# U's input evicted by ScalarE in the first layer norm, the last outputs stored singly, and seven products for eight from U's block 2 in the second half

### What is the reference?

```python
xn = _layernorm(x)                              # 2048 x 1024 per core
x2 = _layernorm(xn) * gamma + beta              # input of the recurrent attention
q, k, v = heads(x2 @ Wq), heads(x2 @ Wk), heads(x2 @ Wv)
alpha = sigmoid(heads(x2 @ Wa + ba))
S_t = alpha_t * S_(t-1) + k_t v_t^T;  o_t = S_t^T q_t          # 8 heads of 64
attn = o @ Wo + xn
h = silu(xn @ w1.T * w1_s) * (xn @ w2.T * w2_s)  # U: 1024 -> 4096, ternary weights
h = gelu(h @ h1.T * h1_s); h = gelu(h @ h2.T * h2_s)           # 4096 -> 4096
out = x + attn + h @ w3.T * w3_s                 # 4096 -> 1024
```

### Which lines change?

Three things change. In the first layer norm ScalarE evicts the turned tiles to `xn`, VectorE's order is changed so that tiles 0 to 3 are scaled before the statistics of tile 4, the second norm's scales are computed once for all eight tiles, and U's first three weights are asked for after input tiles 1, 4 and 6 in place of 3, 5 and 7; the constants are loaded after tile 4. In the second half the first three blocks of U go block by block, and blocks 2 to 5 also go by seven products, so the sums of inputs are made in slots 0 to 3. The last four output tiles of the second half are each stored once they are ready; all outputs go in the order in which they are computed.

```diff
-U_UNIT = [(i, ti) for ti in range(NTT) for i in range(3)]
-U_UNIT += [(i, ti) for i in range(3, NHC) for ti in range(NTT)]
+U_UNIT = [[(i, ti) for ti in range(NTT) for i in range(3)], [(i, ti) for i in range(3) for ti in range(NTT)]]
+U_UNIT = [u + [(i, ti) for i in range(3, NHC) for ti in range(NTT)] for u in U_UNIT]
...
-W_FIRST, W_END = 6, 20
+W_FIRST, W_END = (6, 2), 20
...
-TX_AT = (4, 5, 6, 7)
+TX_AT = ((4, 5, 6, 7), (0, 1, 2, 3))
...
             for tt in range(NT128):
                 load_x(0, tt)
-                if tt == 1:
+                if tt == 4:
                     sp.dma_start(out=cv[:, :], in_=cv_d[:, :]).then_inc(vec_ld, 16)
...
                 for c in range(LAYER_PAIRS[2]):
-                    sp.wait_ge(ve_out, N_W * h + 4 * (c + 1))
-                    for q in range(4):
+
+                    one = h == 1 and c == LAYER_PAIRS[2] - 1
+                    for n, q in enumerate((0, 3, 1, 2)):
                         i = 4 * c + q
+                        sp.wait_ge(ve_out, N_W * h + 4 * c + (n + 1 if one else 4))
                         sp.dma_start(out=rows(out_d, c + LAYER_PAIRS[2] * (q // 2), q % 2),
                                      in_=res_t[i % 8][:, :]).then_inc(out_st[i % 8], 16)
...
-            gp.wait_ge(x_ld[3], 16)
+            gp.wait_ge(x_ld[1], 16)
             load_u(0, 0)
-            gp.wait_ge(x_ld[5], 16)
+            gp.wait_ge(x_ld[4], 16)
             load_u(0, 1)
-            gp.wait_ge(x_ld[7], 16)
+            gp.wait_ge(x_ld[6], 16)
             load_u(0, 2)
...
-                pe.wait_ge(ve_xe, 4)
+                pe.wait_ge(ac_xe, 4)
                 gate_and_value(0, 0)
                 turn_xn(4)
                 turn_xn(5)
                 gate_and_value(0, 1)
                 turn_xn(6)
+                turn_xn(7)
                 gate_and_value(0, 2)
-                turn_xn(7)
...
+            def ln_var2():
+                mv = mvall[:, :].rearrange("q (t c) -> q c t", c=8)
+                ve.wait_ge(ac_r1, 1)
+                ve.tensor_tensor(mv[:, 5, :], mv[:, 1, :], mv[:, 4, :], ALU.mult).then_inc(ve_r1, 1)
...
             def ln():
                 ln_stats(0)
                 ln_stats(1)
-                for tt in range(NT128):
-                    ln_scale(tt)
-                    if tt + 2 < NT128:
-                        ln_stats(tt + 2)
-                    xn_back(tt)
-                    if tt == NT128 - EARLY:
-                        ve.wait_ge(vec_ld, 16)
-                    if tt >= NT128 - EARLY:
-                        gated(0, tt - NT128 + EARLY)
+                ln_scale(0)
+                ln_stats(2)
+                ln_scale(1)
+                ln_stats(3)
+                ln_scale(2)
+                ln_scale(3)
+                for tt in range(4, NT128):
+                    ln_stats(tt)
+                    if tt > 4:
+                        ln_scale(tt - 1)
+                ln_scale(NT128 - 1)
+                ln_var2()
+                ve.wait_ge(vec_ld, 16)
+                for k in range(EARLY):
+                    gated(0, k)
...
+            def ln_front0(g):
+                mv = mvcol[g]
+                ac.wait_ge(ve_st, g + 1)
+                chain(ac.activation(mv[:, 2:3], mv[:, 1:2], AF.Ln, bias=cc[:, 0:1]))
+                ac.activation(mv[:, 3:4], mv[:, 2:3], AF.Exp, scale=-0.5).then_inc(ac_rs, 1)
+
+            def xn_back0(g):
+                ac.wait_ge(pe_tx, g + 1)
+                ac.copy(tile_cols(xn, g), pT_xn[ln_bank(g)][:, :]).then_inc(ac_xe, 1)
...
             def ln():
-                for tt in range(NT128):
-                    ln_front(tt)
+                mv = mvall[:, :].rearrange("q (t c) -> q c t", c=8)
+                ln_front0(0)
+                ln_front0(1)
+                xn_back0(0)
+                ln_front0(2)
+                xn_back0(1)
+                ln_front0(3)
+                xn_back0(2)
+                xn_back0(3)
+                for tt in range(4, NT128):
+                    ln_front0(tt)
+                xn_back0(4)
+                xn_back0(5)
+                ac.activation(mv[:, 4, :], mv[:, 2, :], AF.Exp, scale=-1.0).then_inc(ac_r1, 1)
+                ac.wait_ge(ve_r1, 1)
+                chain(ac.activation(mv[:, 6, :], mv[:, 5, :], AF.Ln, bias=cc[:, 0:1]))
+                ac.activation(mv[:, 7, :], mv[:, 6, :], AF.Exp, scale=-0.5).then_inc(ac_r2, NT128)
                 ac.wait_ge(vec_ld, 16)
-                for k in range(EARLY):
-                    silu(0, k)
+                silu(0, 0)
+                xn_back0(6)
+                silu(0, 1)
+                xn_back0(7)
+                silu(0, 2)
```

More of the change, by code:

```diff
@@ L93, with in_blocks, by_blocks, block_no @@
 U_ORDER = [i // 2 + NKC * (i % 2) for i in range(NHC)]
-U_UNIT = [(i, ti) for ti in range(NTT) for i in range(3)]
-U_UNIT += [(i, ti) for i in range(3, NHC) for ti in range(NTT)]
-W_FIRST, W_END = 6, 20
[L103 to L123, removed]
-TX_AT = (4, 5, 6, 7)
+U_UNIT = [[(i, ti) for ti in range(NTT) for i in range(3)], [(i, ti) for i in range(3) for ti in range(NTT)]]
+U_UNIT = [u + [(i, ti) for i in range(3, NHC) for ti in range(NTT)] for u in U_UNIT]
+W_FIRST, W_END = (6, 2), 20
+W_INDEX = []
+for _h in range(2):
+    _order = [(i - (name == "P4"), name) for i in range(W_FIRST[_h], W_END + 1)
+              for name in ("P1", "P5", "P4", "P6", "P3", "P2", "P7")]
+    _order = [(i, name) for i, name in _order if W_FIRST[_h] <= i < W_END]
+    W_INDEX.append({step: n + 1 for n, step in enumerate(_order)})
+def in_blocks(h, i):
+    return W_FIRST[h] <= i < W_END
+def by_blocks(h, k):
+    return in_blocks(h, k // 2)
+def block_no(h, i):
+    return (W_END - W_FIRST[0]) * h + i - W_FIRST[h]
+def w_count(h, i, name):
+    return len(W_INDEX[0]) * h + W_INDEX[h][i, name]
+def w_all(h):
+    return sum(len(x) for x in W_INDEX[:h + 1])
+def u_all(h):
+    return sum(N_U - 2 * (W_END - W_FIRST[x]) for x in range(h + 1))
+def u_count(h, k):
+    return u_all(h - 1) + (k if k < 2 * W_FIRST[h] else k - 2 * (W_END - W_FIRST[h])) + 1
+def u_done(h, i):
+    return u_count(h, max(k for k, u in enumerate(U_UNIT[h]) if u[0] == i))
+TX_AT = ((4, 5, 6, 7), (0, 1, 2, 3))
 EARLY = 3
@@ L219, in build_program @@
         ve_xe = sem("ve_xe")
+        ac_xe = sem("ac_xe")
+        ac_r1 = sem("ac_r1")
+        ve_r1 = sem("ve_r1")
         ac_x2 = sem("ac_x2")
@@ L301, in build_program @@
         stats = [sb(f"stats{i}", [128, 12], F32) for i in range(3)]
-        mvcol = [sb(f"mvcol{i}", [128, 8], F32) for i in range(NT128)]
+        mvall = sb("mvall", [128, NT128 * 8], F32)
+        mvcol = [mvall[:, 8 * i:8 * i + 8] for i in range(NT128)]
         cc = sb("cc", [128, 2], F32)
@@ L551, in load_u @@
             def load_u(h, i):
-                if i - 3 in U_DONE:
-                    gp.wait_ge(pe_u, N_S * h + U_DONE[i - 3])
+                if i >= 3 and in_blocks(h, i - 3):
+                    gp.wait_ge(pe_wu, w_count(h, i - 3, "P4"))
                 elif i >= 3:
-                    gp.wait_ge(pe_wu, N_WP * h + W_INDEX[i - 3, "P4"])
+                    gp.wait_ge(pe_u, u_done(h, i - 3))
                 gp.dma_start(out=w1b[3 * h + i % 3][:, :], in_=w1_d[U_ORDER[i]].rearrange("p c o -> p (c o)")
@@ L576, in load_weights @@
                 elif before >= 0 and before - (5 * N_P + 5) * h < 2:
-                    gp.wait_ge(pe_wu, N_WP * (h + 1))
+                    gp.wait_ge(pe_wu, w_all(h))
                     gp.wait_ge(ve_u, N_U * h + 2 * W_END)
                 elif before >= 0:
-                    gp.wait_ge(pe_u, N_S * (h + 1))
+                    gp.wait_ge(pe_u, u_all(h))
                 oc = c + (LAYER_PAIRS[st] if j in (RA21, RA22) else 0)
@@ L645, in turn_xn @@
                 pe.wait_ge(ve_sc, g + 1)
[L646 to L649, removed]
+                if g > NT128:
+                    pe.wait_ge(ve_xe, g - NT128)
+                elif 2 <= g < NT128:
+                    pe.wait_ge(ac_xe, g - 1)
                 for dc in range(NDC):
@@ L688, in gate_and_value @@
             def gate_and_value(h, k):
-                (i, ti), K = U_UNIT[k], N_U * h + k
+                (i, ti), K = U_UNIT[h][k], N_U * h + k
                 if k == 2 * W_END:
@@ L708, in block_product @@
                 a11, a12, a21, a22, s1, s2, s4 = w_blocks(h, i)
-                n = N_WB * h + i - W_FIRST
+                n = block_no(h, i)
                 if name == "P1":
-                    pe.wait_ge(ve_u, N_U * h + (2 * i - 1 if i == W_FIRST else 2 * i - 2))
+                    pe.wait_ge(ve_u, N_U * h + (2 * i - 1 if i == W_FIRST[h] else 2 * i - 2))
                     pe.wait_ge(u1_ld[i % 3], u_loads(h, i))
@@ L714, in block_product @@
                 elif name == "P5":
-                    if i > W_FIRST:
+                    if i > W_FIRST[h]:
                         pe.wait_ge(ve_c12, n)
@@ L749, in u_first @@
                 i = k // 2
-                if not by_blocks(k):
```

(78 more changed lines are left out.)

### What did one profiled run look like?

How to read it: one execution, slowest core, us unless ns; L and a number is a source line. 1 busy time by engine, 2 the same in 40 slices (tenths; PEclk the granted TensorE clock), 3 DMA queues, 4 the chain that set the end, 5 groups by cost and what they waited for, 6 DMA issues and landing times.

```text
span 2393.8 us, 31577 instructions; the slowest of 8 cores (2390.2 to 2393.8 us)
## 1 busy us (share of the span) xinstructions
PE 2350.3 (98%) x11360; PEld 1076.3 (45%) x11360; DVE 954.5 (40%) x1321; ACT 663.1 (28%) x1098; POOL 239.1 (10%) x462
## 2 busy tenths in 40 slices
PE   6999999999999999999999999999999999999998
PEld 3444444444444444444444444444444444444443
DVE  5467842222243222227544777322222522222253
ACT  4787211111111111112326851111111111111110
POOL 1111100000000000000011111000000000000000
PEclk9999999999999999999999999999999999999999
DMA  7345965555554545557963469545455555555576
GB/s 145 56 75 87 155 138 88 88 89 88 87 88 85 88 85 89 86 90 143 192 116 61 74 105 166 115 80 91 85 89 88 89 88 88 89 88 88 86 133 133
DMA packets 84965, 239.11 MB, mean 100 GB/s; under 512 B 9424, under 2 KB 9552, under 8 KB 84304
## 3 DMA queue, kind: packets, MB, share of 16 engines
q0 software_dynamic: 63936, 195.06, 49.2%
q1 hardware_dynamic: 20880, 42.03, 7.2%
HBM read 415.32 MB, written 16.78 MB: 181 GB/s over the span
## 4 chain that ended last, share of the span: by engine, by line
PE 94%; DVE 2%; issue 1%; ACT 1%; DMA 1%; SPq 0%; DVEq 0%; ACTq 0%
PE pX L898 41%; PE pZ L898 20%; PE pu L701 10%; PE pY L898 10%; PE pu L742 5%; PE pG L794 3%; DMA xin<-x 1%; PE pG L803 1%; PE pH L890 1%; PE pG L890 1%; PE pT_x L663 0%; DVE xn_tile L992 0%; PE pH L865 0%; PE pH L874 0%; ACT L1472 0%
## 5 line engine op out<-in xcount | busy, mean ns | idle before, releaser
L898 PE MATMUL pX<-region,ring 128*128 128x512 bf16 x4608 | 1030.3, 379 | 0.0
L898 PEld LDWEIGHTS pX<-region,ring 128*128 128x128 bf16 x4608 | 450.7, 98 | 542.5
L898 PE MATMUL pZ<-region,ring 128*128 128x512 bf16 x2304 | 520.8, 379 | 0.5 <-DVE ring L1249 0.5
L898 PEld LDWEIGHTS pZ<-region,ring 128*128 128x128 bf16 x2304 | 225.3, 98 | 272.0 <-issue 0.6
L1287 DVE TENSOR_TENSOR ring<-ring,ring 128x2048 bf16<-128x2048 bf16 x72 | 88.2, 1225 | 588.5 <-PE pY L898 588.5
L898 PE MATMUL pY<-region,ring 128*128 128x512 bf16 x1152 | 260.4, 379 | 0.0
L1272 DVE TENSOR_TENSOR ring<-ring,ring 128x2048 bf16<-128x2048 bf16 x72 | 88.2, 1225 | 385.7 <-PE pX L898 385.7
L898 PEld LDWEIGHTS pY<-region,ring 128*128 128x128 bf16 x1152 | 112.7, 98 | 135.7
L701 PE MATMUL pu<-xn,w1b 128*128 128x512 bf16 x576 | 139.2, 385 | 2.2 <-DVE xn L1007 2.2
L584 POOL DMA_DIRECT2D ring<-h2t x128 | 67.5, 530 | 706.0 <-PE pX L898 549.0
L701 PE MATMUL pu<-xn,w2b 128*128 128x512 bf16 x576 | 137.7, 382 | 0.0
(11 more groups left out here) (134 smaller groups left out, 1793.1 us busy)
## 6 DMA issues: line engine op xcount, KB each, us to landing
ring<-h1t POOLq DMA_DIRECT2D x128, 512.0 KB, 7.0
ring<-h2t POOLq DMA_DIRECT2D x128, 512.0 KB, 6.9
w1b<-w1t POOLq DMA_DIRECT2D x64, 256.0 KB, 5.4
w2b<-w2t POOLq DMA_DIRECT2D x64, 256.0 KB, 6.3
ring<-w3t POOLq DMA_DIRECT2D x32, 512.0 KB, 10.7
xin<-x SPq DMA_DIRECT2D x16, 512.0 KB, 9.3
xf_t<-xf SPq DMA_DIRECT2D x32, 256.0 KB, 6.1
res<-xf_t SPq DMA_DIRECT2D x32, 256.0 KB, 10.5
```

The costliest lines, as they stand in the source:

```text
L898: op = pe.matmul(bank[:, :], w[:, kc * 128:(kc + 1) * 128], region[b][:, kc * 512:(kc + 1) * 512], start=(start and kc == 0), stop=True, s ...
```

### How fast was the old version?

| what | before |
|---|---|
| median of 3 runs | 2398.97 us (2396.8 to 2795.78) |
| the profiled execution's own time | 2395.41 us |
| its span, slowest core | 2393.8 us (cores 2390.2 to 2393.8) |
| TensorE busy | 2350.3 us, 98% |
| VectorE, ScalarE busy | 954.5 us, 40%; 663.1 us, 28% |
| chain that ended last, by engine | TensorE 94%, VectorE 2%, ScalarE 1%, DMA 1%, issue 1% |
| granted TensorE clock | 0.997 to 0.998 on every core |

### What happened to the run time?

Change in run time: -0.36%.

The changed kernel takes 2388.34 us (median of 7 runs, 2386.82 to 2866.01) against 2397.31 us before (median of 7 runs): ratio 0.9964, 95% interval 0.9952 to 0.9977, so about 8.6 us less. The profiled execution took 2387.76 us with a span of 2386.1 us on the slowest core, core 3, which was the slowest before too, with 2393.8 us.

What follows compares the result with a forecast made beforehand. TensorE was taken to set the time, busy for 2350 of 2394 us. Layer norm 7.5, second half 2.7 and tail 2.7 summed to 12.9 us off 2399.0: 2386 us, range 2380 to 2394.

Steps and rivals of the forecast that it cites:

- The layer norm: First layer norm: evictions on ScalarE cut VectorE from 2.81 to about 2.1 us a tile; U's fourth unit starts 7.5 us earlier.
- The three units: U's first three units in the first norm: 6.6, 5 and 4 us, with four turns, put the fourth near 36.5.
- The seven products from block 2: Second half's U: four more blocks take 28 matmuls for 32, 3.45 us less; net 2.7 us.
- Sixteen matmuls cost 3.45 us: Second half's U: the sixteen matmuls that four more blocks save cost 3.45 us, so 3.45 us go.
- the copy before the third product: Second half, first of these products: no projections stand between, so the copy costs TensorE about 0.7 us.
- "room": ScalarE and VectorE have room for the new blocks, by the first half's stretch, where TensorE idled 2.8 of 150 us.
- The tail: Behind the last output: three stores go earlier, one is left at about 4 us in place of 6.6; 2.7 us off.
- The strongest way to the other side: First norm: earlier weights delay input tiles, fourth unit 3 us later; new blocks wait over 0.86 us each: 2402 us.

### Why was the prediction right?

It forecast 2386 us with a range of 2380 to 2394, and 2388.34 was measured. The gain of 12.9 us that it summed was 8.6 to 9; that the time came out closer is luck, since the sum was taken off 2399.0 us, the median of three runs, and seven runs put the kernel before at 2397.31. The main cause of the gain is the first layer norm: with that part alone put back the kernel took 0.9993 of the time before (0.9981 to 1.0004) in place of 0.9964, so about 7 of the 8.6 us went. In the profiles TensorE reached U's fourth unit at 36.65 us in the mean of the cores, where it was 43.55. (A unit is 16 matmuls of one block of hidden columns for one token tile; the first three run inside the norm.)

- The layer norm, forecast at 7.5 us: right, with 6.9. The forecast said that VectorE paces the norm at 2.81 us a tile, that without the 0.68 us eviction it needs 2.1, and that the fourth unit then starts near 36.5. The trace shows 2.22 us a tile. The first unit started at 18.7 in the mean (18 was forecast). That it was VectorE's shorter and reordered work, and not the weights asked for earlier, a run showed with only the loads put back: the fourth unit started at 37.03. The eviction's move and VectorE's new order were not tried apart. The eviction itself became longer, 1.01 us on ScalarE against 0.67 on VectorE, but ScalarE sat idle for 0.45 to 1.28 us before each of the first four (core 3).
- Inside that sum the number came out by luck. The three units were given 6.6, 5 and 4 us without a wait. In the kernel before, the second and third took about 3.5 and 5.1 us on core 3. After the change the three took 5.7, 3.45 and 5.1 there, with a wait of 2.75 us before the third, which needs the bank that the first unit's product frees; that product now stands behind the whole norm on ScalarE and VectorE. The wait and the clock that fell behind it were left out, and the second unit was put too high: the errors cancelled.
- A part of the 6.9 us is TensorE's clock, which the forecast did not speak of. In the kernel before, all eight cores ran the third unit partly at the lower level (4.4 to 5.1 us); after the change four did (5.1 us), and four ran it in 3.45. These four gained 7.9 us to the fourth unit in the mean, the others 5.9.
- The seven products from block 2, forecast at 2.7 us net: the step that failed, in size. "Sixteen matmuls cost 3.45 us" was right, and the copy before the third product cost 0.2 to 0.3 us where 0.7 was allowed. But the forecast took "room" on ScalarE and VectorE from a mean over 150 us and so missed two waits: the attention's projections meet ScalarE's late freeing of a bank twice, not once (1.1 us more), and block 3's weights, needed earlier now, came late behind the load of V's weights on four of eight cores (0.8 to 1.3 us). The second half's U took 296.37 us against 297.28, 0.9 less, and in other executions with the same products 295.9 to 298.6; with these products alone taken back the kernel took 0.9966 of the time before (0.9953 to 0.9978), no difference from the whole change's 0.9964 that is clear of noise. With V's weights asked for behind block 3's the second half's U took 295.5 on every core, and the kernel 0.9955 of the time before (0.9940 to 0.9970).
- The tail, forecast at 2.7 us: right in its mechanism. It fell from 6.03 to 2.78 us in the mean, 3.25 less, because the one store that is left took 2.8 us and not the 4 that were allowed. With the old stores put back in the changed kernel the tail was 4.94, and the time rose by 2.9 us (ratio 0.9976, 0.9965 to 0.9988).
- Not in the forecast: the slowest core ends the kernel, and when the second half's input tiles land differs from core to core. On the slowest core of the changed kernel the stretch that holds the second layer norm was 2.75 us longer than before, and its gain 7.7 us where the mean of the cores gained 10.3. The kernel before, profiled once more, has the same spread (883.25 to 885.87 us), so this isn't shown to be the change's doing.
- The strongest way to the other side, weights that delay the input tiles in the first norm, did happen and lay on the path, but it was small. VectorE waited 0.8 to 1.9 us for the last tile on all eight cores (1.57 on core 3), and on all eight the third unit started 8.6 us after VectorE began on that tile. With only the loads put back no core waited for it; whether the weights or the constants, which moved with them, made it late is not shown.

### What carries over to other kernels?

Where an engine's work per tile sets the start of another, take off it what a less busy engine can do, even if that engine needs longer for it (1.01 us for 0.67 here). Before products are saved in a stretch, ask of each buffer and each load there when it will be needed after the change: in the profile 3.45 us of matmuls became 0.9 through a bank freed late and weights that came late behind a large load, and moving the large load brought a third of that loss back. When a load is moved forward, look at what it delays: the earlier loads let the first unit start 1.9 us sooner on core 3, but they made the last input tile late, and 0.4 us were left at the fourth unit in the mean. With eight cores, count a gain on all of them, since the slowest ends the kernel and the stretches that wait for DMA differ by some us from core to core.

### What did the runs show of the hardware that was not expected?

TensorE's clock fell behind a wait of 2 to 3 us, on some cores only. Busy time and granted clock of TensorE by stretch, core 3 of the changed kernel (stretch, us, busy and instructions, clock, DMA share, GB/s):

```profile
28.00:33.00 5.00, 2.25 (x23) 1.00 1.12 175
33.00:36.00 3.00, 3.00 (x10) 0.61 0.93 161
36.00:38.00 2.00, 2.00 (x8) 0.74 0.34 70
38.00:42.00 4.00, 4.00 (x26) 1.00 0.00 0
```

The same view of its core 1:

```profile
28.00:32.00 4.00, 2.07 (x22) 1.00 1.08 171
32.00:36.00 4.00, 3.94 (x19) 1.00 1.00 158
```

Behind a wait of 2.75 us core 3 ran its third unit partly at the lower of its two levels (1.2 of 2.4 GHz; 0.61 and 0.74 are means over the stretch) and took 5.1 us for it; core 1, behind a wait of 1.99 us, kept the upper level and took 3.45. Four of the eight cores lost 1.7 us or so in this way, but core 5 kept its clock behind 2.73 us and core 6 lost it behind 2.56, so the length of the wait alone doesn't decide. In the kernel with the old stores, otherwise the same, a core lost it behind 2.20 us, and in the one with the old loads all eight kept it behind 1.69 or 1.70. In the kernel before, all eight cores lost it in the same place, behind 2.67 us; there the third unit of core 3 begins with:

```profile
37.22 3.32 PE L701 MATMUL pu<-xn,w1b 128*128 128x512 bf16 x8
```

At the upper level eight such matmuls take 1.89 us in the same trace. The Trainium skill, in "TensorE: Matmul & The Clock Gate", section "What's actually happening", says that the gate follows how busy the engine has been lately; the rows agree in that the clock falls only behind the idle stretch.
